# Masking weights on VectorE, rolling two engines' main work into loops, and two loads in flight, in a conditioned residual channel mix

## The chip, the cores and the metric

The kernel runs on one core of a Trainium2 chip. The metric is the device time of one execution in microseconds (us). The profile is one further execution of the same program, read by the hardware profiler. TensorE (PE) multiplies matrices into PSUM; VectorE (DVE), ScalarE (ACT) and GpSimd (POOL) do elementwise work, GpSimd without access to PSUM; SyncE (SP) and ScalarE issue the DMAs between HBM and the on-chip SBUF.

## The reference

All data are float32. `x` is 128 samples of 64 channels by 1024 positions (32 MB). A small network turns each sample's condition into eight attention weights, which mix eight 64x64 channel matrices and eight bias vectors; the sample is multiplied with its own mixed matrix and added to itself.

```python
h = gelu(cond_128 @ W0 + b0)                 # 128 x 128
h = gelu(h @ W1 + b1)
att = softmax(h @ W2 + b2)                   # 128 x 8
agg_w = einsum('bk,koi->boi', att, weight)   # 128 x 64 x 64
agg_b = att @ bias_k                         # 128 x 64
out = x + einsum('boi,bih->boh', agg_w, x) + agg_b[:, :, None]
```

## The kernel before

**Head.** The small network runs once, in some 14 us, across PE, DVE and ACT. PE then mixes the weights for all samples at once (L329) and DVE transposes the result into the tile `blocks` (L270, L273); L279 adds the identity to the diagonal places, so that the residual comes out of the same product. It does this in two instructions, for the first 8 quads (`SOON`) and for the other 24, each adding one to `blocks_ready`.

**Tiling.** Four samples are a quad (32 quads) and two quads an eighth (the code says EIGHTS, 16 of them); an eighth is 2 MB of `x`. `ring` in SBUF has ten slots, each for one eighth. An eighth is loaded into its slot, its result overwrites it there, and it is stored from there. SP issues the loads (`sync_program`): ten without any wait, the others each behind the store that frees its slot. ACT issues the stores (L224).

**One quad.** GpSimd writes two staged copies: `stage_blocks` (L175) multiplies the quad's 128x128 weight block by the masks `sample_mask`, one instruction for each of two sample positions, into `staged_blocks`; `stage_x` (L169) copies the quad's `x` from the ring into `staged_x`, 128x2048. Both tiles have two places (`PAIR`), used by turns. PE then does 16 matmuls (L345, in a loop of 16 iterations with two quads each) into half of PSUM and adds one to `multiplied`. DVE (L286) writes the two "straight" quarters from PSUM to the ring with the bias added, ACT (L219) the two "crossed" ones. Before PE begins quad g+2 it waits for four semaphores: `x_staged`, `blocks_staged`, and `straight_free` and `crossed_free` of quad g, since that quad's PSUM half is used again. GpSimd waits for `multiplied` of quad g before it writes the staged tiles of quad g+2.

Apart from PE's loop every engine's program is unrolled, so its instructions stand in the order of the Python loops.

Of the kernel before, what the change touches and what calls it, by code (L numbers as in the profile page):

```python
# [5 lines left out]
def cond_resid_kernel(nc, x, cond, w0, b0, w1, b1, w2, b2, weight, bias_k, out):  # L6

    fp32 = mybir.dt.float32
    ALU = mybir.AluOpType
# [13 lines left out]
    SLOTS = 10  # L23
# [5 lines left out]
    SOON = 8  # L29
    assert TG * TO * C == 2 * BANK and 2 * TR == NB and PAIR * 2 * HB == NB  # L30
# [8 lines left out]
    with ctx:  # L39
# [3 lines left out]
        def sem(name):  # L43
            return ctx.enter_context(nc.semaphore(name))
# [49 lines left out]
        x_in = [sem(f"x_in{k}") for k in range(SLOTS)]  # L94
# [55 lines left out]

        def gpsimd_program(pool):
# [10 lines left out]
            def stage_x(g):  # L162
                if g == 0:
                    pool.wait_ge(first_quad_in, 16)
                else:
                    pool.wait_ge(x_in[g // 2 % SLOTS], 16 * (g // 2 // SLOTS + 1))
                if g >= PAIR:
                    pool.wait_ge(multiplied, g - PAIR + 1)
                nc.gpsimd.tensor_copy(staged_x[:, g % PAIR, :, :], ring[:, g // 2 % SLOTS, g % 2, :, :]).then_inc(x_staged, 1)  # L169

            def stage_blocks(g):
                if g >= PAIR:
                    pool.wait_ge(multiplied, g - PAIR + 1)
                for u in range(2):
                    last = nc.gpsimd.tensor_scalar(staged_blocks[:, g % PAIR, :, :, u, :].rearrange("p a e q -> p (a e) q"),  # L175
                                                   blocks[:, g, :, :, :].rearrange("p a e q -> p (a e) q"),
                                                   sample_mask[:, u:u + 1], None, ALU.mult)
                last.then_inc(blocks_staged, 1)
# [3 lines left out]
            for g in range(PAIR):  # L182
                stage_x(g)
            pool.wait_ge(samples_ready, 1)
            pool.wait_ge(blocks_ready, 1)
            for g in range(PAIR):
                stage_blocks(g)
            for g in range(PAIR, QUADS):
                if g == SOON:
                    pool.wait_ge(blocks_ready, 2)  # L190
                stage_blocks(g)
                stage_x(g)
# [35 lines left out]
        def vector_program(dve):  # L228
# [46 lines left out]

            dve.wait_ge(eyes_ready, 1)
            for few in (slice(0, SOON), slice(SOON, QUADS)):
                same = blocks[:, few, :, :, :].rearrange("p n i r q -> p n (i r) q")[:, :, 0:4:3, :]
# [101 lines left out]
```

## Time and profile before

| | us |
|---|---|
| median of 3 runs | 164.57 (164.48 to 164.73) |
| the profiled execution's own time | 164.92 |
| its span, first to last instruction | 163.4 |
| PE busy | 122.7 |
| GpSimd busy | 99.1 |
| DVE busy | 95.7 |
| ACT busy | 74.5 |
| last PE matmul | 140.0 |
| last store issued | 142.7 |

The span leaves out 1.5 us of the profiled execution's time. The busy times are for the whole span. The DMA share is the mean over the core's 16 DMA engines; queue q1 carries what SP issues (the loads of `x` and two weight matrices), q10 what ACT issues (the stores and the other small inputs).

### The profile page before, as it was taken

The page shows a single profiled execution, that of the slowest core. Times are in us where ns is not written, and L with a number is a line of the kernel's source. Part 1 is how long each engine was busy: PE and PEld are TensorE (multiplying, and loading weights), DVE is VectorE, ACT ScalarE, POOL GpSimd, SP SyncE. Part 2 cuts the span into 40 slices and gives each one's busy share as a digit, 9 for nine tenths or more (in the row PEclk, how much of TensorE's full clock was granted, in tenths as well). Part 3 has the DMA queues.
Part 4 walks back from the last instruction along what each step waited for, and adds up shares of the span by engine and source line. Part 5 has one row for each costly group of instructions (what it writes and reads, how often), then busy time and mean ns, then how long its engine had stood idle before and what let it go on. Part 6 is the DMA issues. An engine that isn't in the chain of part 4 may idle for free.

```text
span 163.4 us, 1633 instructions
## 1 busy us (share of the span) xinstructions
PE 122.7 (75%) x562; PEld 60.9 (37%) x562; DVE 95.7 (59%) x88; ACT 74.5 (46%) x70; POOL 99.1 (61%) x104
## 2 busy tenths in 40 slices
PE   0469304999999999999999999999999999200000
PEld 0246202444444454444545444444545454000000
DVE  2016992077776677776777766777767777600000
ACT  0350000066765666655676655767556666500000
POOL 1016208088888788888888887888888883000000
PEclk9999955699999999999999999999999999955555
DMA  5999999999999999999999999999999999999995
GB/s 167 398 392 423 423 425 421 417 423 421 425 431 427 425 429 427 425 423 427 431 425 429 427 423 429 431 423 429 431 421 429 433 421 429 431 423 429 431 425 213
DMA packets 9465, 67.47 MB, mean 413 GB/s; under 512 B 756, under 2 KB 1270, under 8 KB 1270
## 3 DMA queue, kind: packets, MB, share of 16 engines
q1 hardware_dynamic: 4656, 33.63, 49.8%
q10 hardware_dynamic: 4806, 33.82, 49.1%
q14 instruction: 3, 0.02, 0.0%
HBM read 33.89 MB, written 33.55 MB: 413 GB/s over the span
## 4 chain that ended last, share of the span: by engine, by line
PE 73%; DVE 7%; DMA 3%; POOL 2%; ACT 1%; issue 1%; DVEq 0%; POOLq 0%
PE psum L345 69%; DMA cond_sb<-in_cond_dram 3%; DVE blocks L270 2%; DVE blocks L273 2%; DVE ring L286 2%; POOL staged_blocks L175 2%; PE psum L329 1%; ACT L209 1%; PE psum L315 1%; PE psum L303 0%; PE psum L299 0%; PE psum L297 0%; PE psum L301 0%; DVE blocks L279 0%; PE psum L310 0%
## 5 line engine op out<-in xcount | busy, mean ns | idle before, releaser
L345 PE MATMUL psum<-staged_x,staged_blocks 64*128 64x512 f32 x512 | 113.0, 601 | 9.1 <-POOL staged_blocks L175 9.1
L286 DVE TENSOR_SCALAR ring<-psum,bias_mixed 64x1024 f32<-64x1024 f32 x64 | 82.1, 1283 | 34.9 <-PE psum L345 34.4
L219 ACT ACTIVATE ring<-psum,bias_mixed 64x1024 f32<-64x1024 f32 x64 | 71.0, 1110 | 59.6 <-PE psum L345 59.2
L345 PEld LDWEIGHTS psum<-staged_x,staged_blocks 64*128 64x128 f32 x512 | 54.2, 190 | 67.7 <-issue 67.7
L169 POOL COPY staged_x<-ring 128x2048 f32<-128x2048 f32 x32 | 60.4, 1889 | 2.1 <-DVE att_blocks L254 2.1
L175 POOL TENSOR_SCALAR staged_blocks<-blocks,sample_mask 128x128 f32<-128x128 f32 x64 | 39.1, 623 | 24.6 <-PE psum L345 17.8
L158 POOL COPY bias_wide<-bias_sets 8x128 f32<-8x128 f32 x2 | 0.5, 281 | 9.6 <-DMA bias_sets<-in_L_cond_bias_k_dram 9.6
L293 PE MATMUL psum<-identity,cond_sb 128*128 128x128 f32 x1 | 0.5, 477 | 6.3 <-DMA cond_sb<-in_cond_dram 6.3
L329 PE MATMUL psum<-wsets,att_blocks 32*128 32x256 f32 x32 | 4.1, 631 | 0.0
L270 DVE STREAM_TRANSPOSE blocks<-psum 128x1024 f32<-128x1024 f32 x2 | 3.7, 1910 | 0.2 <-PE psum L329 0.2
L273 DVE STREAM_TRANSPOSE blocks<-psum 128x1024 f32<-128x1024 f32 x2 | 3.6, 1865 | 0.0
L204 ACT ACT_TABLE_LOAD x1 | 1.3, 1283 | 4.2 <-issue 4.2
L329 PEld LDWEIGHTS psum<-wsets,att_blocks 32*128 32x128 f32 x32 | 2.7, 321 | 0.8 <-DVE bias_mixed L264 0.7
L240 DVE COPY cond_t<-psum 128x128 f32<-128x128 f32 x1 | 0.3, 292 | 4.6 <-PE psum L293 4.6
L293 PEld LDWEIGHTS psum<-identity,cond_sb 128*128 128x128 f32 x1 | 0.2, 183 | 6.3 <-DMA cond_sb<-in_cond_dram 6.3
L279 DVE TENSOR_TENSOR blocks<-blocks,eyes 128x512 f32<-128x512 f32 (+1 forms) x2 | 2.4, 1222 | 0.1
L243 DVE TENSOR_REDUCE neg_max<-psum 128x1 f32<-128x8 f32 x1 | 0.2, 168 | 3.6 <-PE psum L307 3.6
L264 DVE COPY bias_mixed<-psum 32x32 f32<-32x32 f32 x8 | 1.5, 187 | 0.8 <-PE psum L315 0.7
L310 PE MATMUL psum<-identity,att 128*128 128x128 f32 x1 | 0.5, 474 | 1.5 <-DVE att L248 1.5
L204 ACT ACTIVATE h_t<-psum 128x128 f32<-128x128 f32 x1 | 0.3, 278 | 2.8 <-PE psum L299 2.8
L315 PE MATMUL psum<-att_t,bias_wide 8*128 8x128 f32 x4 | 1.2, 456 | 0.4 <-DVE att_t L252 0.4
L209 ACT ACT_TABLE_LOAD x1 | 1.3, 1283 | 0.0
(31 smaller groups left out, 12.6 us busy)
## 6 DMA issues: line engine op xcount, KB each, us to landing
out_dram<-ring ACTq DMA_DIRECT2D x16, 2048.0 KB, 26.4
ring<-in_x_dram SPq DMA_DIRECT2D x15, 2048.0 KB, 23.2
ring<-in_x_dram SPq DMA_DIRECT2D x2, 1024.0 KB, 6.3
wsets<-in_L_cond_weight_dram ACTq DMA_DIRECT2D x1, 128.0 KB, 8.5
cond_sb<-in_cond_dram ACTq DMA_DIRECT2D x1, 64.0 KB, 5.5
w_sb<-in_L_cond_W_dram SPq DMA_DIRECT2D x1, 64.0 KB
w_sb<-in_L_cond_W_dram ACTq DMA_DIRECT2D x1, 64.0 KB
b_sb<-in_L_cond_b_dram ACTq DMA_DIRECT2D x2, 0.5 KB
```

Source lines behind the costliest of these rows:

```text
L169: nc.gpsimd.tensor_copy(staged_x[:, g % PAIR, :, :], ring[:, g // 2 % SLOTS, g % 2, :, :]).then_inc(x_staged, 1)
L175: last = nc.gpsimd.tensor_scalar(staged_blocks[:, g % PAIR, :, :, u, :].rearrange("p a e q -> p (a e) q"), blocks[:, g, :, :, :].rearrange ...
L204: nc.scalar.activation(h1_t[:], h1_ps, ACT.Gelu).then_inc(h1_ready, 1)
L209: nc.scalar.activation(exps[:], logits_ps, ACT.Exp, bias=neg_max[:], accum_out=exp_sum[:]).then_inc(exps_ready, 1)
L219: last = nc.scalar.activation(place(g, i, 1 - i), out_row(g, i, 1 - i), ACT.Identity, bias=bias_mixed[half(1 - i), 1, g:g + 1])
L270: nc.vector.transpose(block_places(0, ri), mixed_weights(0, ri)).then_inc(transposed, 1)
L273: nc.vector.transpose(block_places(1, ri), mixed_weights(1, ri)).then_inc(transposed, 1)
L279: nc.vector.tensor_tensor(out=same, in0=same, in1=eyes[:].unsqueeze(1).unsqueeze(1) .to_broadcast([P, few.stop - few.start, 2, Q]), op=ALU ...
L286: last = nc.vector.tensor_scalar(place(g, i, i), out_row(g, i, i), bias_mixed[half(i), 0, g:g + 1], None, ALU.add)
L315: last = nc.tensor.matmul(bias_ps[:, r, :], bias_wide[:, r, :, :].rearrange("k t q -> k (t q)"), att_t[:], start=True, stop=True)
L329: last = nc.tensor.matmul(psum[:, k * TO * C:(k + 1) * TO * C], att_blocks[rows, g, :, :].rearrange("p w n -> p (w n)"), wsets[rows, :], s ...
L345: last = nc.tensor.matmul(psum[:, k * H + b * BANK:k * H + (b + 1) * BANK], staged_blocks[half(i), p, ri, :, :, :].rearrange("p e u q -> p ...
```

## The change

1. **Masks.** `stage_blocks` moves from GpSimd to DVE. For the first two quads it stands between the two additions of the identity; after that DVE does it in each quad, once `multiplied` of quad g has come, for quad g+2, ahead of the two writes into the ring. In the last two quads it stages blocks that nobody reads.
2. **Loops.** GpSimd's copies from the fifth on run in a loop of 7 iterations with 4 copies each; DVE's quads in a loop of 16 iterations with 2 quads each. Addresses and awaited counts are now worked out from the loop's register.
3. **Loads.** The ten semaphores `x_in` become two, for even and odd eighths. So that each has one load in flight at most, SP issues load n only when load n-2 has landed, and, as before, when its slot has been stored.

PE's and ACT's programs are the same. The core of the diff:

```diff
@@ sync_program
             for n in range(EIGHTS):
+                if n >= WAYS:
+                    sp.wait_ge(x_in[n % WAYS], 16 * (n // WAYS))
                 if n >= SLOTS:
                     sp.wait_ge(stored[n % SLOTS], 16 * (n // SLOTS))
@@
-                    sp.dma_start(slot(n), x_eights[n]).then_inc(x_in[n % SLOTS], 16)
+                    sp.dma_start(slot(n), x_eights[n]).then_inc(x_in[n % WAYS], 16)
@@ gpsimd_program
-            for g in range(PAIR, QUADS):
-                if g == SOON:
-                    pool.wait_ge(blocks_ready, 2)
-                stage_blocks(g)
-                stage_x(g)
+            with pool.Fori(0, EIGHTS // WAYS - 1) as m:
+                for e in range(WAYS):
+                    pool.wait_ge(x_in[e], 16 * m + 2 * 16)
+                    for j in range(2):
+                        pool.wait_ge(multiplied, 2 * WAYS * m + 2 * WAYS + 2 * e + j - PAIR + 1)
+                        stage_x(j, (WAYS * m + WAYS + e) % SLOTS)
@@ vector_program
-            for g in range(QUADS):
-                dve.wait_ge(multiplied, g + 1)
-                for i in range(2):
-                    last = nc.vector.tensor_scalar(place(g, i, i), out_row(g, i, i), bias_mixed[half(i), 0, g:g + 1], None,
-                                                   ALU.add)
-                last.then_inc(straight_free, 1)
+            with dve.Fori(0, EIGHTS) as m:
+                for j in range(2):
+                    dve.wait_ge(multiplied, 2 * m + j + 1)
+                    stage_blocks(j, (2 * m + j + PAIR) % QUADS)
+                    for i in range(2):
+                        last = nc.vector.tensor_scalar(ring[half(i), bass.ds(m % SLOTS, 1), j, i, :].rearrange("p n h -> p (n h)"),
+                                                       out_row(j, i, i), bias_mixed[half(i), 0, bass.ds(2 * m + j, 1)], None,
+                                                       ALU.add)
+                    last.then_inc(straight_free, 1)
```

On DVE, at the end of the head and in the quads, stood before (L279 adds the identity, L286 writes the ring):

```order
16 L279 TENSOR_TENSOR blocks<-blocks,eyes 128x8x2x32 [waits transposed,eyes_ready]
17 L279 TENSOR_TENSOR blocks<-blocks,eyes 128x24x2x32
18 L286 TENSOR_SCALAR ring<-psum,bias_mixed 64x1024 [waits multiplied,bias_ready]
19 L286 TENSOR_SCALAR ring<-psum,bias_mixed 64x1024
20 L286 TENSOR_SCALAR ring<-psum,bias_mixed 64x1024 [waits multiplied]
21 L286 TENSOR_SCALAR ring<-psum,bias_mixed 64x1024
```

and now (L286 is the identity, L272 the mask, L297 the ring; ISA rows do register arithmetic):

```order
16 L286 TENSOR_TENSOR blocks<-blocks,eyes 128x8x2x32 [waits transposed,eyes_ready]
17 L272 TENSOR_SCALAR staged_blocks<-blocks,sample_mask 128x4x32 [waits blocks_ready,samples_ready]
18 L272 TENSOR_SCALAR staged_blocks<-blocks,sample_mask 128x4x32 x3
19 L286 TENSOR_TENSOR blocks<-blocks,eyes 128x24x2x32
20 L292 UNCONDITIONAL_BRANCH [waits blocks_ready,bias_ready]
21 L292 ISA
22 L272 ISA [waits multiplied]
23 L272 TENSOR_SCALAR staged_blocks<-blocks,sample_mask 128x4x32 x2
24 L297 ISA
25 L297 TENSOR_SCALAR ring<-psum,bias_mixed 64x1024
26 L297 ISA
27 L297 TENSOR_SCALAR ring<-psum,bias_mixed 64x1024
```

Two mask instructions now stand between each wait for `multiplied` and the ring writes that free PSUM.

On GpSimd, for the third and the fourth quad, stood before:

```order
14 L175 TENSOR_SCALAR staged_blocks<-blocks,sample_mask 128x4x32 [waits multiplied]
15 L175 TENSOR_SCALAR staged_blocks<-blocks,sample_mask 128x4x32
16 L169 COPY staged_x<-ring 128x2048 [waits multiplied,x_in1]
17 L175 TENSOR_SCALAR staged_blocks<-blocks,sample_mask 128x4x32 [waits multiplied]
18 L175 TENSOR_SCALAR staged_blocks<-blocks,sample_mask 128x4x32
19 L169 COPY staged_x<-ring 128x2048 [waits multiplied,x_in1]
```

and now, with the first half of the loop that follows:

```order
12 L168 COPY staged_x<-ring 128x2048 [waits multiplied,x_in1]
13 L168 COPY staged_x<-ring 128x2048 [waits multiplied]
14 L181 UNCONDITIONAL_BRANCH
15 L181 ISA
16 L185 ISA [waits x_in0]
17 L168 ISA [waits multiplied]
18 L168 COPY staged_x<-ring 128x2048
19 L185 REGISTER_ALU
20 L168 ISA [waits multiplied]
21 L168 COPY staged_x<-ring 128x2048
```

The copy now comes right behind GpSimd's wait for `multiplied`, the same event for which DVE waits ahead of its masks.

## Rows read from the trace of the kernel before

**Rows 1.** The page: span, DMA share in tenths and rate in 40 slices
```profile
span 163.4 us, 1633 instructions
...
DMA  5999999999999999999999999999999999999995
GB/s 167 398 392 423 423 425 421 417 423 421 425 431 427 425 429 427 425 423 427 431 425 429 427 423 429 431 423 429 431 421 429 433 421 429 431 423 429 431 425 213
```

**Rows 2.** Four stretches: start:end, length, busy us by engine, clock, DMA share, GB/s
```profile
38.80:126.00 87.20, 87.20 (x405) 41.82 (x402) 64.14 (x50) 55.49 (x50) 75.88 (x76) 1.00 1.01 427
126.00:142.70 16.70, 14.01 (x66) 6.59 (x64) 12.82 (x10) 11.10 (x10) 9.05 (x9) 1.00 1.01 429
142.70:163.40 20.70, 0.00 (x0) 0.00 (x0) 0.00 (x0) 0.00 (x0) 0.00 (x0) 0.53 0.91 385
...
27.00:33.00 6.00, 6.00 (x20) 2.82 (x22) 0.18 (x1) 0.26 (x1) 1.08 (x3) 0.66 1.00 418
```

**Rows 3.** DMA issues of the stores (tile out_dram) and queues from 126 us on
```profile
L224 ACTq DMA_DIRECT2D out_dram<-ring x16: 373/378/425, 38.8 to 142.7; - x16
...
DMA to landing us min/median/max: 13.8/26.4/34.9
...
q10 hardware_dynamic: 1976, 15.14, 95.7%
```

**Rows 4.** The page's costliest groups: busy, mean ns of one, idle time before, its releaser
```profile
L345 PE MATMUL psum<-staged_x,staged_blocks 64*128 64x512 f32 x512 | 113.0, 601 | 9.1 <-POOL staged_blocks L175 9.1
L286 DVE TENSOR_SCALAR ring<-psum,bias_mixed 64x1024 f32<-64x1024 f32 x64 | 82.1, 1283 | 34.9 <-PE psum L345 34.4
...
L175 POOL TENSOR_SCALAR staged_blocks<-blocks,sample_mask 128x128 f32<-128x128 f32 x64 | 39.1, 623 | 24.6 <-PE psum L345 17.8
```

**Rows 5.** Timeline of three engines: start, length, engine, instructions [idle before, releaser]
```profile
23.32 2.36 DVE L279 TENSOR_TENSOR blocks<-blocks,eyes 128x512 f32<-128x512 f32 x2
24.20 3.69 POOL L175 TENSOR_SCALAR staged_blocks<-blocks,sample_mask 128x128 f32<-128x128 f32 x4 [6.79 <-DVE blocks L279]
26.96 18.29 PE L345 MATMUL psum<-staged_x,staged_blocks 64*128 64x512 f32 x74 [9.14 <-POOL staged_blocks L175]
...
32.82 2.58 DVE L286 TENSOR_SCALAR ring<-psum,bias_mixed 64x1024 f32<-64x1024 f32 x2 [7.15 <-PE psum L345]
36.18 2.58 DVE L286 TENSOR_SCALAR ring<-psum,bias_mixed 64x1024 f32<-64x1024 f32 x2 [0.77 <-PE psum L345]
39.66 2.58 DVE L286 TENSOR_SCALAR ring<-psum,bias_mixed 64x1024 f32<-64x1024 f32 x2 [0.91 <-PE psum L345]
...
36.24 1.18 POOL L175 TENSOR_SCALAR staged_blocks<-blocks,sample_mask 128x128 f32<-128x128 f32 x2 [0.42 <-PE psum L345]
37.37 1.89 POOL L169 COPY staged_x<-ring 128x2048 f32<-128x2048 f32 x1
```

**Rows 6.** GpSimd's masks by tile: ns min/median/max, first and last start
```profile
L175 POOL TENSOR_SCALAR staged_blocks<-blocks,sample_mask x64: 597/602/1956, 24.2 to 133.8; 128x128 f32<-128x128 f32 x64
```

**Rows 7.** Groups kept apart by shape: busy us, mean ns of one
```profile
L279 DVE TENSOR_TENSOR blocks<-blocks,eyes 128x1536 f32<-128x1536 f32 x1 | 1.8, 1751 | 0.0
...
L279 DVE TENSOR_TENSOR blocks<-blocks,eyes 128x512 f32<-128x512 f32 x1 | 0.7, 693 | 0.1
...
L248 DVE TENSOR_SCALAR att<-exps,inv_sum 128x128 f32<-128x128 f32 x1 | 0.3, 286 | 0.0
```

**Rows 8.** Timeline of PE's weight loads, at a quad's end and within a quad
```profile
42.01 0.22 PEld L345 LDWEIGHTS psum<-staged_x,staged_blocks 64*128 64x128 f32 x2 [0.21 <-issue]
42.81 0.33 PEld L345 LDWEIGHTS psum<-staged_x,staged_blocks 64*128 64x128 f32 x4 [0.58 <-issue]
```

**Rows 9.** Tile ring, all DMAs; then SP's timeline: loads 10 and 11
```profile
DMA to landing us min/median/max: 5.3/23.4/44.4
...
52.58 0.37 SPq L149 DMA_DIRECT2D ring<-in_x_dram  x1
...
62.53 0.37 SPq L149 DMA_DIRECT2D ring<-in_x_dram  x1
```

More of the change, by code:

```diff
@@ L29, in cond_resid_kernel @@
     SOON = 8
+    WAYS = 2
     assert TG * TO * C == 2 * BANK and 2 * TR == NB and PAIR * 2 * HB == NB
@@ L93, in cond_resid_kernel @@
         wsets_in, bias_sets_in = sem("wsets_in"), sem("bias_sets_in")
-        x_in = [sem(f"x_in{k}") for k in range(SLOTS)]
+        x_in = [sem(f"x_in{k}") for k in range(WAYS)]
         first_quad_in = sem("first_quad_in")
@@ L160, in gpsimd_program @@
             last.then_inc(bias_widened, 1)
[L162 to L178, printed above, removed]
@@ L181, in gpsimd_program, with stage_x @@
-            pool.wait_ge(att_blocked, 1)
-            for g in range(PAIR):
-                stage_x(g)
-            pool.wait_ge(samples_ready, 1)
-            pool.wait_ge(blocks_ready, 1)
-            for g in range(PAIR):
-                stage_blocks(g)
-            for g in range(PAIR, QUADS):
-                if g == SOON:
-                    pool.wait_ge(blocks_ready, 2)
-                stage_blocks(g)
-                stage_x(g)
+            def stage_x(j, k):
+                nc.gpsimd.tensor_copy(staged_x[:, j, :, :].rearrange("p r h -> p (r h)"),
+                                      ring[:, bass.ds(k, 1), j, :, :].rearrange("p n r h -> p (n r h)")).then_inc(x_staged, 1)
@@ new lines, in gpsimd_program @@
+            pool.wait_ge(att_blocked, 1)
+            pool.wait_ge(first_quad_in, 16)
+            stage_x(0, 0)
+            pool.wait_ge(x_in[0], 16)
+            stage_x(1, 0)
+            pool.wait_ge(x_in[1], 16)
+            for j in range(2):
+                pool.wait_ge(multiplied, j + 1)
+                stage_x(j, 1)
+            with pool.Fori(0, EIGHTS // WAYS - 1) as m:
[4 more added lines that the diff above has]
+                        stage_x(j, (WAYS * m + WAYS + e) % SLOTS)
@@ L274, in vector_program, with stage_blocks @@
             dve.wait_ge(transposed, 4).then_inc(straight_free, PAIR)
+            def stage_blocks(p, g):
+                for u in range(2):
+                    last = nc.vector.tensor_scalar(staged_blocks[:, p, :, :, u, :].rearrange("p a e q -> p (a e) q"),
+                                                   blocks[:, bass.ds(g, 1), :, :, :].rearrange("p n a e q -> p (n a e) q"),
+                                                   sample_mask[:, u:u + 1], None, ALU.mult)
+                last.then_inc(blocks_staged, 1)
             dve.wait_ge(eyes_ready, 1)
             for few in (slice(0, SOON), slice(SOON, QUADS)):
+                if few.start == SOON:
+                    dve.wait_ge(samples_ready, 1)
+                    dve.wait_ge(blocks_ready, 1)
+                    for p in range(PAIR):
+                        stage_blocks(p, p)
                 same = blocks[:, few, :, :, :].rearrange("p n i r q -> p n (i r) q")[:, :, 0:4:3, :]
@@ L282, in vector_program @@
             dve.wait_ge(bias_ready, 1)
-            for g in range(QUADS):
-                dve.wait_ge(multiplied, g + 1)
-                for i in range(2):
-                    last = nc.vector.tensor_scalar(place(g, i, i), out_row(g, i, i), bias_mixed[half(i), 0, g:g + 1], None,
-                                                   ALU.add)
-                last.then_inc(straight_free, 1)
+            dve.wait_ge(blocks_ready, 2)
+            with dve.Fori(0, EIGHTS) as m:
+                for j in range(2):
+                    dve.wait_ge(multiplied, 2 * m + j + 1)
[5 more added lines that the diff above has]
+                    last.then_inc(straight_free, 1)
         def tensor_program(pe):
```

## The prediction

> **What bounds the kernel now.** I read the page's 40 slices first. The DMA row stands at nine tenths or more from the second slice to the last but one, at 390 to 433 GB/s [rows 1]. The windows say it by stage: 427 GB/s between 38.8 and 126 us, 429 until 142.7, and a DMA share of 1.01 in both [rows 2]. So the DMA engines are the bound of the whole program, and as long as they have work the span is that of 67.5 MB and stays at 163.4 us.
>
> The chain of waits names PE instead, for 69% of the span. That is the chain that issued the last store, not what this store then waited for. ACT issues it at 142.7 us and after that no engine is busy for 20.7 us [rows 2, 3]. From 126 us on only the stores' queue moves anything, 15.14 MB [rows 3]: 7.2 stores of 2.10 MB, while only three are still issued in that time. The stores are queued up, and 13.8 to 34.9 us pass between issue and landing [rows 3].
>
> How late may compute be? One store takes 2.10 MB / 428 GB/s = 4.9 us. A store that meets an empty queue takes this and a latency. The shortest landing of the trace is a first 1 MB load with 5.3 us [rows 9], of which 2.5 are its bytes at 422 GB/s, so 2.8 us of latency at most and 0.4 (the issue itself, [rows 3]) at least: 5.3 to 7.7 us for a lone store, and I take the middle, 6.5. The last store can then be issued at 163.4 - 6.5 = 156.9 us without moving the end, 14.2 us later than now. That is 0.95 us for each of the 15 eighths that separate the first store from the last, or **0.47 us per quad on a period of 3.46** (36.18 to 39.66 is 3.48 us, and the next is 3.44) [rows 5]. With the earlier start found below it is 0.55. The question for every edit is whether it lengthens a quad's period beyond about 4.0 us.
>
> **The masks on VectorE.** They leave GpSimd 2 x 0.60 us per quad lighter [rows 6]; its 3.0 us per quad (36.24 to 39.26) were already hidden in 3.46 [rows 5]. They come to DVE ahead of the ring writes. Price of one: DVE has one instruction of the same size, kind and memories, att at L248, 286 ns [rows 7]. Two are 0.57 us; the upper bound is GpSimd's 0.60 each [rows 6], the lower is about 0.4 for two, if they overlap as short ones may. The path from a finished quad to its free PSUM half is now 2.58 us [rows 5]; it becomes 0.57 + 2.58 = 3.15, and register arithmetic behind the wait adds something. PE's own loop has waits and register instructions at a quad's end, and its weight loads pause 0.58 us there against 0.21 within a quad [rows 8], so 0 to 0.37 us; I take 0.1. With 3.25 us (3.05 to 3.6) against the 3.44 that PE needs for the other half, this fits or costs up to 0.2 us per quad, less than the 0.47. Taken alone, the move costs nothing.
>
> **What the masks meet there.** GpSimd's copy of `x`, 1.89 us [rows 5], now stands right behind GpSimd's wait for `multiplied`, and DVE's masks right behind DVE's. Both engines start within a tenth of a microsecond. The trace holds one meeting of this kind. GpSimd's first mask starts at 24.20 while DVE adds the identity from SBUF to SBUF (L279, 1.75 us, until 25.68), and it takes 1956 ns against 597 to 604 of the others [rows 5 to 7]: it ends 0.48 us after DVE's, so it stood still for the whole of DVE's instruction but for 0.12 us of its own start. DVE's took 1751 ns, the 693 of the small one and 1024 elements at 1.03 ns: it was not slowed. The two engines exclude each other on something, for whole instructions. The ring writes of L286 come from PSUM, and beside them GpSimd's work keeps its times, 602 and 1889 ns; they don't take it.
>
> Do the masks? At L286 DVE takes 1283 ns for 1024 elements [rows 4]; at 1.03 ns each, 128 elements would take 1283 - 896 x 1.03 = 360 ns. Att, from SBUF to SBUF, took 286, which is 64 elements less (294). So DVE read such an instruction two at a time, through a second path that the PSUM reader doesn't have, and that is the likely thing that GpSimd needs too. The Trainium skill says the same ("SBUF — State Buffer", Who interferes with whom): copies and tensor_scalar in DVE's two-port modes and GpSimd share one pair of ports, whoever issues first holds it for the whole instruction and the other blocks. The trace agrees where DVE is first (the 1956 ns); the other order no row shows. By that rule the sum is the one below if GpSimd is first, and nothing if DVE is.
>
> The cost of a meeting therefore lies between 0 (DVE gets in first, with both masks, and GpSimd's copy moves back by 0.57, to 2.5 us after the quad's end, hidden in 3.44) and the length of the copy. GpSimd gets in when it is quicker, or between the two masks. In the old program its first instruction starts 0.06 us behind DVE's after the same event (36.18 and 36.24) [rows 5], but DVE now has five register operations behind its wait, GpSimd three in every second quad. It is close; with two openings per quad I hold the copy to be the likelier first, and take the full length, as the one meeting in the trace stopped GpSimd for the full length.
>
> **The sum with the copy first.** From the end of quad g: 0.1 to GpSimd's start, 1.89 for the copy, less 0.12 of overlap, 0.57 masks, 2.58 ring writes, 0.1 to PE: 5.12 us, and then PE's 3.44 for quad g+2. While DVE is held, quad g+1 runs through, and DVE is behind for it too, so two quads take 8.56 us in place of 6.92. The first matmul moves up: L279's first part ends at 24.0, two masks on DVE until 24.6, PE at 24.7 in place of 26.96 [rows 5]. Quad 0 takes 5.8 us (26.96 to 32.8, at a mean granted clock of 0.66 in its stretch [rows 2], 1.2 GHz for part of it and then 2.4) and ends at 30.5, quad 1 at 33.9; GpSimd's next copy holds the ports until 35.8, then 0.57 + 2.58: the first store is issued at 39.0 (38.8 before). Fifteen times 8.56 later, at 167.4, comes the last. All other bytes would be moved by 158.5, so it meets an empty queue and lands at 167.4 + 6.5 = 173.9. Outside the span lie 1.5 us, and the median lies 0.35 below the profiled execution: **175.1 us, 6% slower**. With masks of 0.4 for two and a lone store of 5.3 it is 171.3, with 0.3 us more of register work and 7.7 for the store 178.5.
>
> **Loads two at a time.** Until 38.8 us only loads run, and any idle time of the DMA engines counts in full. SP waits for load n-2, while load n-1 has 4.9 us of bytes ahead; an issue takes 0.4 and the latency at most 2.8 [rows 3, 9], so 1.7 us remain. The same holds with stores beside, where a load takes 9.8 us. From load 10 on nothing changes: it was issued at 52.6, load 11 at 62.5, behind stores that land 9.9 us apart [rows 9], and load n-2 has landed at about that time. Cost 0; the upper bound is 0.3 us at each of seven boundaries, 2 us. What is queued behind SP's waits is only further loads.
>
> **The loops.** A loop's branch costs DVE or GpSimd time in which they wait for PE, if DVE isn't the bound; for DVE in the slow case it is within the 0.1 to 0.37 us above. The masks that DVE makes in vain for quads 32 and 33 add 0.57 us ahead of the last ring writes, part of the 8.56.
>
> **The rivals.**
> - *No contention that counts*: DVE is first, or its masks don't take the ports. The period stays 3.44 to 3.6, the last store is issued by 144 us and the end doesn't move: 164.5 us (164.25 to 164.9). For it: the closeness of the start, and that no row shows DVE waiting for GpSimd. Against: two openings in every quad.
> - *Slower by another way*: DVE itself is the bound. With masks at GpSimd's 0.60 and 0.37 of registers it needs 1.2 + 2.58 + 0.37 = 4.15 us; above the point of 4.0 this costs 0.15 x 30 = 4.5 us, 169. Bubbles between loads would give 165 to 166.6. Or copy and masks collide in only some quads: a period of 4.1 gives 167 to 168.
> - *Faster*: until 38.8 us loads alone run, at 417 to 425 GB/s, in place of 427 [rows 1, 2]. Stores that start earlier, or a shallower queue of loads, could win back up to 1.2% of those 38 us, 0.45 us: 164.1. Nothing in the rows says that they do.
>
> **How the numbers follow.** Copy first: 0.48. No contention: 0.38. Slower otherwise: 0.08. Faster: 0.06. A measurement of this kernel can tell about 0.2%, 0.33 us, from no change. Faster 0.06, same 0.38, slower 0.56. The likeliest case's own range is 171 to 178.5; since the second has more than 0.2, the range reaches down to 164.3, and up to 178, which leaves out the ends of both.
>
> **What would show it.** If I am right, the masks on DVE, or one of each two, have a mean near 1 to 2 us in place of 0.29, PE waits for DVE (not GpSimd) about 1.6 us per two quads, the DMA share falls below nine tenths after 126 us, and the last store is issued near 167 and lands 6.5 us later. If the rival is, GpSimd's copies are at 1.9 to 2.5 us and the masks at 0.3, the last store is issued near 141 to 144, and the slices of DMA look as before. Gaps in the slices before 38.8 us would show the loads' window at fault. A DVE that is busy without a stretched mask and a quad's period above 4 us would make register work the cause.

## The result, and the profile after

The changed kernel takes **181.20 us**, the median of 5 runs (180.76 to 181.82), beside 164.63 (164.48 to 164.93) of the kernel before in the same session: a ratio of 1.1006 [1.098, 1.1032]. The profiled execution took 180.76 us, 1.46 more than its span. Forecast were 175.1 us and a range of 164.3 to 178.0. The sign and the place came as written; the amount did not, and the time lies above the range. The ratios below leave out one execution, of the kernel with two loads in flight and DVE's loop, which took 276.64 us in place of 164.6 to 165.4; no trace says why.

First the page of the kernel after: span, DMA share and rate and TensorE's granted clock in 40 slices, and the chain of waits by engine.

```profile
span 179.3 us, 1836 instructions
...
PEclk9999858999999999999969999999999999999995
DMA  6999999999999999999999999999994929292948
GB/s 193 385 411 422 426 419 424 420 424 424 430 426 428 431 422 431 428 426 430 426 428 430 426 426 431 422 431 430 424 430 208 380 88 380 88 380 88 380 205 351
...
PE 40%; DVE 31%; issue 18%; DMA 3%; DVEq 2%; ACT 1%; ACTq 0%
```

Read the DMA row against [rows 1]. Up to slice 30 (134 us) it is the same row but for the first slice. Then it alternates between 9 and 2: each store finds an empty queue, is moved alone, and the DMA engines wait for the next. Up to there the program is bound by DMA, and from there on by compute. In the chain of waits DVE has appeared with 31%. The windows say the same, with the columns of [rows 2]:

```profile
38.30:126.00 87.70, 69.88 (x307) 32.93 (x304) 76.88 (x76) 43.49 (x40) 37.25 (x20) 0.98 1.01 427
126.00:172.80 46.80, 35.69 (x160) 16.96 (x160) 41.70 (x45) 23.07 (x21) 15.85 (x9) 1.00 0.66 277
172.80:179.30 6.50, 0.00 (x0) 0.00 (x0) 0.00 (x0) 0.00 (x0) 0.00 (x0) 0.64 0.78 323
80.00:89.00 9.00, 7.14 (x34) 3.39 (x35) 8.07 (x9) 4.47 (x5) 3.83 (x3) 1.00 1.01 427
89.00:93.00 4.00, 4.00 (x12) 2.01 (x14) 2.93 (x4) 0.30 (x1) 0.09 (x1) 0.57 1.01 426
```

Before 126 us PE was busy for 87.2 of 87.2 us [rows 2]; now it is for 69.9 of 87.7, while the DMA engines still move 427 GB/s. So for more than a hundred microseconds the loss is there and costs nothing. It shows at the end: once the queue of stores is used up, each later quad moves the end.

The costliest groups, with the columns of [rows 4]:

```profile
L357 PE MATMUL psum<-staged_x,staged_blocks 64*128 64x512 f32 x512 | 117.5, 609 | 34.1 <-DVE ring L297 27.2
L168 POOL COPY staged_x<-ring 128x2048 f32 (+1 forms) x32 | 60.6, 1896 | 90.1 <-PE psum L357 68.1
L297 DVE TENSOR_SCALAR ring<-psum,bias_mixed 64x1024 f32 x64 | 82.1, 1283 | 1.5
L272 DVE TENSOR_SCALAR staged_blocks<-blocks,sample_mask 128x128 f32 (+1 forms) x68 | 45.4, 710 | 18.2 <-PE psum L357 17.6
```

The releaser of PE's idle time has changed: 9.1 us of waits for GpSimd's masks before [rows 4], 27.2 us of waits for DVE's ring writes now. The ring writes have kept their 1283 ns. The masks have a mean of 710 ns, where one of this size needs 0.28; a mean so far above the shortest instruction asks for the view by tile, which gives the least, the median and the greatest:

```profile
L272 DVE TENSOR_SCALAR staged_blocks<-blocks,sample_mask x68: 273/282/1994, 24.1 to 169.9; 128x128 f32 x64, 128x128 f32<-128x128 f32 x4
L168 POOL COPY staged_x<-ring x32: 1887/1896/1897, 13.7 to 160.6; 128x2048 f32 x28, 128x2048 f32<-128x2048 f32 x4
...
L218 ACTq DMA_DIRECT2D out_dram<-ring x16: 373/378/425, 38.3 to 172.8; - x16
...
DMA to landing us min/median/max: 6.4/14.7/19.5
```

Half of the masks take 0.28 us, and some take nearly 2. GpSimd's copy is never longer than 1897 ns: of the two, DVE is the one that stands still. The last store is issued at 172.8 and lands 6.5 us later; before, landing took 13.8 us or more [rows 3].

One cycle of two quads, as [rows 5] showed it of before:

```profile
65.71 2.23 ACT L213 ACTIVATE ring<-psum,bias_mixed 64x1024 f32<-64x1024 f32 x2 [3.30 <-PE psum L357]
65.90 2.17 DVE L272 TENSOR_SCALAR staged_blocks<-blocks,sample_mask 128x128 f32 x2 [0.81 <-PE psum L357]
65.90 1.90 POOL L168 COPY staged_x<-ring 128x2048 f32 x1 [3.70 <-DMA ring<-in_x_dram]
68.10 2.58 DVE L297 TENSOR_SCALAR ring<-psum,bias_mixed 64x1024 f32 x2
69.27 1.90 POOL L168 COPY staged_x<-ring 128x2048 f32 x1 [1.48 <-PE psum L357]
70.71 0.73 DVE L272 TENSOR_SCALAR staged_blocks<-blocks,sample_mask 128x128 f32 x2
70.93 4.56 PE L357 MATMUL psum<-staged_x,staged_blocks 64*128 64x512 f32 x20 [1.83 <-DVE ring L297]
71.47 2.58 DVE L297 TENSOR_SCALAR ring<-psum,bias_mixed 64x1024 f32 x2
74.67 1.11 ACT L213 ACTIVATE ring<-psum,bias_mixed 64x1024 f32<-64x1024 f32 x1 [3.30 <-PE psum L357]
74.86 1.98 DVE L272 TENSOR_SCALAR staged_blocks<-blocks,sample_mask 128x128 f32 x1 [0.81 <-PE psum L357]
```

A quad ends at 65.7 (ACT starts). At 65.90 the copy and the first mask start together; the mask takes until 0.08 us after the copy's end, the second until 0.2 later, and the ring writes of the finished quad start at 68.10; with no mask ahead of them they would start at some 65.85, 0.14 us behind ACT, as a run below shows. PE, which needs the PSUM half that they empty, stands for 1.83 us. The next quad ended at about 69.1, while DVE was writing; DVE comes to its masks at 70.71, when the copy has only 0.46 us left: the two masks take 0.73 us there, and nobody waits for the quarter of a microsecond more. So one meeting in two costs nearly the copy's full length. The cycle closes at 74.67: 8.96 us for two quads, 6.92 before.

### The profile page after: what moved, and what is told of

It reads as the page before. It is cut to its first block, busy times and chain, and to the rows that moved or that the text cites. A ratio compares the mean times of both kernels' runs of the same rounds, so it can differ in the third digit from the quotient of the medians.

```text
span 179.3 us, 1836 instructions
## 1 busy us (share of the span) xinstructions
PE 127.3 (71%) x562; PEld 62.2 (35%) x562; DVE 141.1 (79%) x156; ACT 74.5 (42%) x70; POOL 61.8 (34%) x40
## 4 chain that ended last, share of the span: by engine, by line
PE 40%; DVE 31%; issue 18%; DMA 3%; DVEq 2%; ACT 1%; ACTq 0%
PE psum L357 37%; DVE ring L297 22%; DVE staged_blocks L272 4%; DMA b_sb<-in_L_cond_b_dram 3%; DVE blocks L264 2%; DVE blocks L267 2%; DVEq L272 1%; PE psum L341 1%; DVEq L297 1%; ACT L203 1%; PE psum L327 1%; PE psum L309 0%; PE psum L315 0%; PE psum L311 0%; PE psum L313 0%
## 5 line engine op out<-in xcount | busy, mean ns | idle before, releaser
L357 PE MATMUL psum<-staged_x,staged_blocks 64*128 64x512 f32 x512 | 117.5, 609 | 34.1 <-DVE ring L297 27.2
L168 POOL COPY staged_x<-ring 128x2048 f32 (+1 forms) x32 | 60.6, 1896 | 90.1 <-PE psum L357 68.1
L357 PEld LDWEIGHTS psum<-staged_x,staged_blocks 64*128 64x128 f32 x512 | 55.4, 191 | 95.9 <-issue 95.9
L297 DVE TENSOR_SCALAR ring<-psum,bias_mixed 64x1024 f32 x64 | 82.1, 1283 | 1.5
L272 DVE TENSOR_SCALAR staged_blocks<-blocks,sample_mask 128x128 f32 (+1 forms) x68 | 45.4, 710 | 18.2 <-PE psum L357 17.6
L198 ACT ACT_TABLE_LOAD x1 | 1.3, 1283 | 4.2 <-issue 4.2
L286 DVE TENSOR_TENSOR blocks<-blocks,eyes 128x512 f32<-128x512 f32 (+1 forms) x2 | 2.4, 1222 | 0.1
L203 ACT ACT_TABLE_LOAD x1 | 1.3, 1283 | 0.0
```

The lines of the kernel that those rows point to most:

```text
L168: nc.gpsimd.tensor_copy(staged_x[:, j, :, :].rearrange("p r h -> p (r h)"), ring[:, bass.ds(k, 1), j, :, :].rearrange("p n r h -> p (n r h ...
L198: nc.scalar.activation(h1_t[:], h1_ps, ACT.Gelu).then_inc(h1_ready, 1)
L203: nc.scalar.activation(exps[:], logits_ps, ACT.Exp, bias=neg_max[:], accum_out=exp_sum[:]).then_inc(exps_ready, 1)
L272: last = nc.vector.tensor_scalar(staged_blocks[:, p, :, :, u, :].rearrange("p a e q -> p (a e) q"), blocks[:, bass.ds(g, 1), :, :, :].rear ...
L286: nc.vector.tensor_tensor(out=same, in0=same, in1=eyes[:].unsqueeze(1).unsqueeze(1) .to_broadcast([P, few.stop - few.start, 2, Q]), op=ALU ...
L297: last = nc.vector.tensor_scalar(ring[half(i), bass.ds(m % SLOTS, 1), j, i, :].rearrange("p n h -> p (n h)"), out_row(j, i, i), bias_mixed ...
```

## Experiments

The theory, which the expectations call the port theory: masks in which DVE reads two elements at a time, from SBUF to SBUF, and GpSimd's copy exclude each other, and the price is the copy's length once in two quads. The rivals: register and loop work on DVE, DVE's own 0.57 us of masks per quad, and bubbles between the loads. Each run below is set against runs of the kernel before on the same chip.

### The masks alone on VectorE, in an unrolled program

```diff
     (kernel before; GpSimd's stage_blocks is removed)
+            def stage_blocks(g):
+                for u in range(2):
+                    last = nc.vector.tensor_scalar(staged_blocks[:, g % PAIR, :, :, u, :]...,
+                                                   blocks[:, g, :, :, :]...,
+                                                   sample_mask[:, u:u + 1], None, ALU.mult)
+                last.then_inc(blocks_staged, 1)
...
             for g in range(QUADS):
                 dve.wait_ge(multiplied, g + 1)
+                if g + PAIR < QUADS:
+                    stage_blocks(g + PAIR)
```

> The kernel before with one part of the change: the masks move to VectorE, ahead of its ring writes, all in unrolled code, with ten load semaphores and ten loads queued. Port theory (VectorE's mask and GpSimd's copy, both released by the end of a quad, exclude each other): if the copy is still in first, the masks are stretched to some 1.9 us and the time is near that of the changed kernel, 177 to 181 us; without the register arithmetic VectorE may instead be first, and then 164.6 us with masks of 0.28 us. Loop theory (the loops' register arithmetic on VectorE makes the quad longer): 164.6 us, since there is no loop on it. Load theory (the window of two loads starves the DMA engines): 164.6 us.

Measured: 178.03 us, ratio 1.0806 [1.0779, 1.0833]; span 176.7, 8.7 us per eighth. The time goes up without a loop, without a register in any address and with the ten load semaphores of before. This run makes most of the change's loss, with one part of it. Its masks by tile, and one meeting:

```profile
L262 DVE TENSOR_SCALAR staged_blocks<-blocks,sample_mask x64: 272/286/1967, 24.2 to 160.7; 128x128 f32<-128x128 f32 x64
...
65.99 2.12 DVE L262 TENSOR_SCALAR staged_blocks<-blocks,sample_mask 128x128 f32<-128x128 f32 x2
66.06 1.96 POOL L169 COPY staged_x<-ring 128x2048 f32<-128x2048 f32 x1 [2.99 <-PE psum L344]
```

Here DVE starts 0.07 us ahead, and its first mask takes 286 ns: it wasn't held. The second, back to back with the first, takes 1915. The copy has got in between the two, which the prediction had named as the second opening. A mask that gets in first protects itself and not the one behind it. Four meetings, the last of them this one, go that way. In the cycles from 74.8 us on the copy is the one ahead, by 0.04 to 0.08 us, and the first mask is held:

```profile
70.75 1.46 DVE L262 TENSOR_SCALAR staged_blocks<-blocks,sample_mask 128x128 f32<-128x128 f32 x2
...
74.81 1.89 POOL L169 COPY staged_x<-ring 128x2048 f32<-128x2048 f32 x1 [2.87 <-PE psum L344]
74.86 1.92 DVE L262 TENSOR_SCALAR staged_blocks<-blocks,sample_mask 128x128 f32<-128x128 f32 x1
```

Two quads take 8.87 us here, and they are made up otherwise than in the changed kernel. The masks of both quads are stretched, to 2.12 and 1.46 us for two, DVE has no gap above 0.04 us from 65.99 to 74.82, and PE stops twice, for about 1.1 and 0.3 to 0.4 us.

The medians of this and the changed kernel are 3.2 us apart, the profiled executions' spans 2.6. The times at which the stores are issued share the 2.6 out: 1.7 are a fall of the granted clock (below) that this trace doesn't have, 1.2 are thirteen intervals of 8.96 against 8.87, 0.8 is the last one, 7.38 against 6.58, and 1.1 come off for the first store, 39.4 here and 38.3 there.

### Order: the ring writes first

```diff
     (changed kernel)
                     dve.wait_ge(multiplied, 2 * m + j + 1)
-                    stage_blocks(j, (2 * m + j + PAIR) % QUADS)
                     for i in range(2):
...
                     last.then_inc(straight_free, 1)
+                    stage_blocks(j, (2 * m + j + PAIR) % QUADS)
```

> The changed kernel with one thing in another order: in each quad VectorE writes the ring first and makes the masks for quad g+2 behind that. Same instructions, same loops, same loads. Port theory: GpSimd's copy (0.2 to 2.1 us after the quad's end) is over when the masks start at about 2.8, so the masks take 0.28 us each, PSUM is free at 2.8 and the masks are ready at 3.4 us, about when TensorE ends the other quad: period 3.45 to 3.6 us, last store issued by 146, 164.6 us. Loop theory and the theory that the masks' own time on VectorE is what costs: nothing is saved, about 181 us. Load theory: about 181 us.

Measured: 164.99 us, ratio 1.001 [0.9989, 1.0031]; the last store is issued at 146.0, an eighth takes 7.25 us. 16.2 of the 16.6 us are gone, with the same instructions, loops, registers and semaphores in another order. Masks by tile, and the timeline of one quad:

```profile
L272 DVE TENSOR_SCALAR staged_blocks<-blocks,sample_mask x68: 277/282/288, 24.2 to 146.2; 128x128 f32 x64, 128x128 f32<-128x128 f32 x4
...
60.10 1.90 POOL L168 COPY staged_x<-ring 128x2048 f32 x1 [1.99 <-PE psum L357]
60.12 2.58 DVE L296 TENSOR_SCALAR ring<-psum,bias_mixed 64x1024 f32 x2 [0.79 <-PE psum L357]
62.74 0.48 DVE L272 TENSOR_SCALAR staged_blocks<-blocks,sample_mask 128x128 f32 x2
```

The copy now runs beside the ring writes, which read PSUM and let it pass; it ends at 62.00, and the masks start at 62.74. No mask is longer than 288 ns. DVE's work per quad is unchanged, so neither the masks' own time nor register work was the cause. An eighth is still 0.3 us longer than before (6.92), and the slack hides that.

### Order: the copy behind the masks

```diff
     (changed kernel)
             for j in range(2):
-                pool.wait_ge(multiplied, j + 1)
+                pool.wait_ge(blocks_staged, j + PAIR + 1)
                 stage_x(j, 1)
...
-                        pool.wait_ge(multiplied, 2 * WAYS * m + 2 * WAYS + 2 * e + j - PAIR + 1)
+                        pool.wait_ge(blocks_staged, 2 * WAYS * m + 2 * WAYS + 2 * e + j + 1)
```

> The changed kernel with GpSimd's copy waiting for blocks_staged of its quad (VectorE's masks done) in place of multiplied; all else the same, the masks still ahead of the ring writes. Port theory: the masks have the ports alone, 0.28 us each, the copy runs from 0.8 to 2.8 us after the quad's end beside the ring writes and is not stretched, VectorE frees PSUM at 3.4 us: period 3.45 to 3.7 us, 164.6 us. Loop theory, or the masks' own time: 181 us, as VectorE has the same instructions in the same order.

Measured: 164.97 us, ratio 1.0012 [0.9992, 1.0033]; last store issued at 145.9. The masks stand ahead of the ring writes, as in the change, and DVE wins each meeting since GpSimd's copy waits for them:

```profile
62.68 0.48 DVE L272 TENSOR_SCALAR staged_blocks<-blocks,sample_mask 128x128 f32 x2 [0.45 <-PE psum L357]
63.32 1.89 POOL L168 COPY staged_x<-ring 128x2048 f32 x1 [1.59 <-DVE staged_blocks L272]
```

This is the rival of the prediction in which DVE gets in first, made true: two masks in 0.48 us, and a copy that is 0.6 us later, which nobody waits for. Its time, 165.0, is near the rival's 164.5.

### Dose: half of the copy

```diff
     (changed kernel; from the third quad on the copy takes the first 1024 of 2048 columns)
+            def stage_half(j, k):
+                nc.gpsimd.tensor_copy(staged_x[:, j, 0, :],
+                                      ring[:, bass.ds(k, 1), j, 0, :]...).then_inc(x_staged, 1)
...
-                stage_x(j, 1)
+                stage_half(j, 1)
...
-                        stage_x(j, (WAYS * m + WAYS + e) % SLOTS)
+                        stage_half(j, (WAYS * m + WAYS + e) % SLOTS)
```

> The changed kernel with GpSimd's copy cut to its first half (1024 of 2048 columns) from the third quad on; the second half of staged_x is left as it was, so the products are of other data. Port theory: the copy takes about 1.0 us in place of 1.9, the stretched mask about 1.1 in place of 1.98, two quads take 8.96 - 0.9 = 8.1 us, the last store is issued near 159 and the time is about 167 us. Loop or load theory: GpSimd's copy is off the path, 181 us.

Measured: 166.98 us, ratio 1.0141 [1.0108, 1.0173]; span 165.1. If masks wait for whole instructions of GpSimd, a shorter copy must shorten them by as much:

```profile
L276 DVE TENSOR_SCALAR staged_blocks<-blocks,sample_mask x68: 272/281/1140, 24.1 to 155.8; 128x128 f32 x64, 128x128 f32<-128x128 f32 x4
L173 POOL COPY staged_x<-ring x30: 1042/1042/1043, 30.5 to 147.3; 128x1024 f32 x28, 128x1024 f32<-128x1024 f32 x2
L222 ACTq DMA_DIRECT2D out_dram<-ring x16: 373/378/425, 37.8 to 158.7; - x16
```

The copy is 0.85 us shorter (1896 to 1042) and the longest mask 0.85 (1994 to 1140). This run also places the point where the slack ends, since it lies just past it: the last store is issued at 158.7 and the span is 165.1. An end at 163.4 leads back by the same 6.4 us to 157.0, and the prediction had 156.9.

### The other parts, without the masks

```diff
     (kernel before: two loads at a time on two semaphores, nothing else)
-        x_in = [sem(f"x_in{k}") for k in range(SLOTS)]
+        x_in = [sem(f"x_in{k}") for k in range(WAYS)]
...
             for n in range(EIGHTS):
+                if n >= WAYS:
+                    sp.wait_ge(x_in[n % WAYS], 16 * (n // WAYS))
...
```

> The kernel before with one part of the change: two loads in flight on two semaphores; masks on GpSimd, all unrolled. Port theory: no meeting of mask and copy, 164.6 us. Load theory: the change's loss, or part of it, is here; up to 2 us were allowed for gaps between loads, 165 to 166.6.

Measured: 164.73 us in 12 runs, ratio 0.9995 [0.9981, 1.0009], span 163.3. The second of these runs adds DVE's main work as a loop:

```diff
     (the kernel above, with DVE's loop of the changed kernel, GpSimd as before)
-            for g in range(QUADS):
-                dve.wait_ge(multiplied, g + 1)
...
+            with dve.Fori(0, EIGHTS) as m:
+                for j in range(2):
+                    dve.wait_ge(multiplied, 2 * m + j + 1)
...
```

> As loads_only, and VectorE's quads in the loop of 16 iterations with register arithmetic; the masks stay on GpSimd, which stays unrolled. Port theory: VectorE's ring writes start some 0.15 us later after each quad and end at 2.75 us, still ahead of 3.44: 164.6 us. Loop theory: slower, up to 181 us.

Measured: 164.94 us, ratio 1.001 [0.9996, 1.0023]. In its timeline DVE's ring writes start 0.14 us behind ACT's (58.10 and 58.24), where without the loop they start at the same time:

```profile
58.10 2.23 ACT L222 ACTIVATE ring<-psum,bias_mixed 64x1024 f32<-64x1024 f32 x2 [1.20 <-PE psum L350]
...
58.24 2.58 DVE L290 TENSOR_SCALAR ring<-psum,bias_mixed 64x1024 f32 x2 [0.80 <-PE psum L350]
```

That is what a loop adds here at a quad's end, about 0.1 to 0.2 us on DVE, and it is hidden. Neither the loads nor DVE's loop costs anything that can be measured. GpSimd's loop was not run by itself; the two orders above keep it, and stand at 165.0.

### Masks on ScalarE

```diff
     (changed kernel; DVE makes only the first two pairs of masks)
                     act.wait_ge(multiplied, g + 1)
+                    if g + PAIR < QUADS:
+                        for u in range(2):
+                            last = nc.scalar.activation(staged_blocks[:, g % PAIR, :, :, u, :]...,
+                                                        blocks[:, g + PAIR, :, :, :]...,
+                                                        ACT.Identity, scale=sample_mask[:, u:u + 1])
+                        last.then_inc(blocks_staged, 1)
```

> The changed kernel with the masks from the third quad on made by ScalarE, ahead of its ring writes, as activations with the mask as scale. Port theory: GpSimd's copy and ScalarE don't exclude each other; ScalarE has 2 masks of about 0.3 us and 2.23 us of ring writes in 3.44 us, so the quad's period stays and the time is 164.6 us. If any engine's masks beside the copy are held up (and not only VectorE's), they would be near 1.9 us and the time 178 us or more.

Measured: 164.92 us, ratio 1.0003 [0.9989, 1.0017]; last store issued at 140.3, 6.85 us per eighth, the shortest of all these kernels.

```profile
L216 ACT ACTIVATE staged_blocks<-blocks,sample_mask x60: 385/394/403, 31.1 to 131.0; 128x128 f32<-128x128 f32 x60
...
L168 POOL COPY staged_x<-ring x32: 1884/1893/1895, 13.7 to 130.8; 128x2048 f32 x28, 128x2048 f32<-128x2048 f32 x4
```

The same masks between the same tiles, beside the same copy, on another engine: neither is stretched. The copy starts some 0.15 us behind the first mask, so the second lies beside it, as in the masks alone. So the tiles and their addresses are not what the two compete for; it is something that DVE and GpSimd have in common. And 2.4 us of earlier last store are worth nothing, as the slack argument says.

### One mask, and masks of an odd shape

Two more runs ask what decides the meeting. In the first only mask 0 is made from the third quad on, so nothing stands behind it for the copy to catch.

```diff
     (the masks alone on VectorE, as in the first experiment)
                 if g + PAIR < QUADS:
-                    stage_blocks(g + PAIR)
+                    q = g + PAIR
+                    nc.vector.tensor_scalar(staged_blocks[:, q % PAIR, :, :, 0, :]...,
+                                            blocks[:, q, :, :, :]...,
+                                            sample_mask[:, 0:1], None, ALU.mult).then_inc(blocks_staged, 1)
```

> masks_only with the second of the two masks left out in each quad from the third on (its half of staged_blocks keeps an old quad's values, so the products are of other data). There VectorE's first mask started 0.07 us ahead of GpSimd's copy and took 286 ns, the copy came in between the two masks and the second was stretched to 1.9 us. Port theory with two openings: with the first mask alone no opening is left, the copy waits 0.1 to 0.2 us, the quad's period is 3.44 us and the time 164.7 us. If GpSimd gets in first in any case: the mask is stretched to 1.9 us and the time is 175 to 178 us. Mere length of VectorE's work (one mask of 0.28 us less) would give no more than 2 x 0.28 us of 8.87 per two quads, some 174 us.

Measured: 164.62 us, ratio 0.9999 [0.9987, 1.0011]; last store issued at 142.4.

```profile
L284 DVE TENSOR_SCALAR staged_blocks<-blocks,sample_mask x30: 285/286/1966, 31.2 to 132.9; 128x128 f32<-128x128 f32 x30
L169 POOL COPY staged_x<-ring x32: 1884/1942/1945, 13.6 to 133.0; 128x2048 f32<-128x2048 f32 x32
...
60.39 0.29 DVE L284 TENSOR_SCALAR staged_blocks<-blocks,sample_mask 128x128 f32<-128x128 f32 x1 [0.53 <-PE psum L347]
60.49 1.94 POOL L169 COPY staged_x<-ring 128x2048 f32<-128x2048 f32 x1 [1.49 <-PE psum L347]
```

The mask is 0.10 us ahead and keeps its 0.286 us; now it is the copy that is stretched, by 0.05 us (1942 ns against 1893). The first two masks of the run were caught (1966 and 908 ns), all others were not, and the kernel recovered. The exclusion works in both directions, and a lead of 0.1 us decides it.

In the second the masks cover three of the four groups, 96 elements of 128: the destination then has three rows of 32.

```diff
     (changed kernel)
-                    stage_blocks(j, (2 * m + j + PAIR) % QUADS)
+                    for u in range(2):
+                        last = nc.vector.tensor_scalar(staged_blocks[:, j, :, :, u, :]...[:, 0:3, :],
+                                                       blocks[:, bass.ds((2 * m + j + PAIR) % QUADS, 1), :, :, :]
+                                                       ...[:, 0:3, :],
+                                                       sample_mask[:, u:u + 1], None, ALU.mult)
+                    last.then_inc(blocks_staged, 1)
```

> The changed kernel with each mask of the loop cut from 4 groups of 32 elements to 3 (the fourth group keeps old values, so the products are of other data). The output then has an odd outermost size, 3, and the input 96 elements in a row; a mask that VectorE reads two elements at a time has 48 steps, one that it reads singly 96, 32 more than the full mask now has. Port theory, if the odd size makes VectorE read singly by one path: the masks take 280 + 32 x 1.04 = 0.31 us each, beside the copy, none is stretched, and the time is 164.9 us. If VectorE still reads two at a time: 0.26 us or less where alone, stretched to 1.9 us beside the copy, and 180 us. If length of work counts and not ports: 180 us with masks of any kind.

Measured: 165.04 us, ratio 1.0021 [1.0009, 1.0033]; last store issued at 148.1.

```profile
L296 DVE TENSOR_SCALAR staged_blocks<-blocks,sample_mask x64: 301/308/314, 31.5 to 145.1; 128x96 f32 x64
...
60.66 0.53 DVE L296 TENSOR_SCALAR staged_blocks<-blocks,sample_mask 128x96 f32 x2 [0.61 <-PE psum L362]
60.66 1.89 POOL L168 COPY staged_x<-ring 128x2048 f32 x1 [1.93 <-PE psum L362]
```

Three quarters of the elements take longer than all of them (308 ns against 282). That is what one element at a time gives: 96 steps in place of 64 are 32 more, at 1.03 ns each [rows 7] some 315 ns. And now both engines start at 60.66, the tie that cost 1.7 us in the changed kernel, and nothing is held. So, among instructions with one source, it is the reading two at a time that the copy excludes. The Trainium skill gives the condition for it ("VectorE: DVE Perf Modes", What auto-detection actually checks): a single source and the destination in SBUF, with outermost sizes both even or equal. The trace agrees with the odd destination, three rows of 32; that the source is one run of 96, and so not equal to it, is read from the edit and stands in no row.

## Why the prediction was right and wrong, point by point

**What bounds the kernel, and the slack.** Right. The last store was said to have until 156.9 us; the half copy puts that point at 157.0. That it came out to 0.1 us is in part luck: the lone store's 6.5 us was the middle of 5.3 to 7.7, with no row for the middle, and measured 6.4 to 6.5. The eight kernels that issue their last store earlier, the one before among them, have spans of 162.8 to 163.7 us wherever it falls between 140.3 and 148.1 us; in the three that issue it later, at 158.7, 170.2 and 172.8, the end moves with it.

**The masks' own price.** Right: 0.28 us for one was 0.286 in the prediction. Two in a row take 0.48 us where nothing meets them, a little less than the 0.57 of the sum. Register work is 0.19 us from the quad's end to DVE's start, against 0.1 taken.

**The meeting.** Right in mechanism and in place, and near in length. Two masks took 2.17 us where they take 0.48 with nothing beside them, so the copy held DVE for 1.69 us, its own 1.90 less 0.21; the prediction had 1.77, and once in two quads. The prediction rested on one row, in which GpSimd had waited; that the other order exists was inferred, and the masks alone, the two orders and the half copy show it. That row was also of another kind: L279 adds two tensors, both in SBUF, at 1.03 ns per element, so DVE didn't read a single source two at a time there. The step from it to the masks was a guess that the runs bore out. Of the two openings that made the copy the likelier first, the changed kernel used only the one at the first mask; the opening between the masks shows in four meetings of the masks alone. The Trainium skill's rule ("SBUF — State Buffer", Who interferes with whom), that whoever issues first holds the pair for the whole instruction, agrees with the runs in both directions: with the mask 0.10 us ahead the copy waited 0.05, with the copy 0.05 us ahead (the masks alone at 74.81) the mask waited 1.64. Who is first can't be read from the starts when they are close. In the changed kernel they are 65.90 and 65.90, and DVE waited; it waited even with its start 0.02 us ahead:

```profile
38.98 1.99 DVE L272 TENSOR_SCALAR staged_blocks<-blocks,sample_mask 128x128 f32 x1 [0.69 <-PE psum L357]
39.00 1.90 POOL L168 COPY staged_x<-ring 128x2048 f32 x1 [3.60 <-DMA ring<-in_x_dram]
```

**The sum: the step that failed.** The prediction wrote "0.1 to PE: 5.12 us, and then PE's 3.44 for quad g+2". Against the timeline of the cycle from 65.71 to 74.67:

| step | predicted, us | measured, us |
|---|---|---|
| quad's end to copy and mask | 0.1 | 0.19 |
| copy, less the overlap, and masks | 2.34 | 2.20 |
| ring writes | 2.58 | 2.58 |
| ring writes' end to PE | 0.1 | 0.25 |
| PE's quad | 3.44 | 3.74 |
| two quads | 8.56 | 8.96 |

The sizes of the collision cancel to 0.05 us. The 0.45 is in PE's part. The half copy closes with the same terms: 0.19 + 1.35 + 2.58 + 0.25 + 3.74 is 8.11 us, the distance between its stores. 3.44 us is the distance from one quad's end to the next in a PE that never stops; a quad that PE starts from standstill took 3.74 to its end, and the timeline has 3.70 for 16 matmuls that stand alone, here in the unrolled kernel with masks on VectorE:

```profile
66.21 3.70 PE L344 MATMUL psum<-staged_x,staged_blocks 64*128 64x512 f32 x16 [0.28 <-DVE ring L285]
```

The likely reason is that a single matmul lasts 0.59 us while they follow each other at 3.44 / 16 = 0.215: while PE runs, each hides most of its length behind the next ones, and the last ones before a stop don't. That is worked out from rows in which the matmuls' ends are modelled, and no run took it apart.

The 6.1 us between 175.1 and 181.2 then come together as follows. From the first store's issue to the last passed 134.5 us (38.3 to 172.8) in place of 128.4. Thirteen intervals of 8.96 are 5.2 us more than 8.56 gives. One interval of 10.70 (from the store at 92.0 us to the one at 102.7) adds 2.1. The last, of 7.38, takes 1.2 back, since GpSimd has no copy left for DVE to meet (the last starts at 160.6): the masks made in vain for quads 32 and 33, which the prediction charged in full, are not held by any. That makes 6.1. The first store was 0.7 us earlier than forecast (38.3 against 39.0), and its landing the 6.5 that had been taken. So the span is 5.4 us above the forecast 173.9. The rest, 0.8 us, is the median: it was taken 0.35 us below the profiled execution, after the kernel before, and lies 0.44 above it.

**The clock.** Not in the sum at all. The interval of 10.70 us is the stretch in which the granted clock of the window from 89 to 93 us is 0.57, 1.2 GHz for most of it and then 2.4 again. In the 9 us before it PE was busy for 7.14. The forecast said that PE would stand for about 1.6 us per two quads and didn't ask what the clock does then. Beyond an interval of 8.96 the fall cost 1.7 us. Why it came in this cycle and in no other is open, and so is whether each of the five executions had it: only the profiled one, with a mean granted clock of 0.958, shows where the clock fell, and the two with the highest mean, 0.971, were the longest, at 181.65 and 181.82 us.

**The range.** The likeliest case's upper end took in larger register work and a longer store, both of which came small, and neither PE's restart nor the clock. Its sum was also too small by its own terms: 0.3 us in each of fifteen intervals and 1.2 for the store are 5.7 on 175.1, which is 180.8 and not 178.5. Even that stays below 181.20. The restart and the clock could only add: a PE that stops is never faster than one that doesn't.

**Loads and loops.** Right: 0.9995 and 1.001, with intervals that hold 1. **What would show it.** The masks near 2 us, the DMA share below nine tenths and the landing of 6.5 us came; PE's waits were 1.83 us where 1.6 was written, and the last store was issued at 172.8 in place of 167.

**A better version.** None of these kernels beats the kernel before. Two orders, the ring writes first or the copy behind the masks, give the change back its loss and keep its loops and two semaphores, at 165.0; the masks on ScalarE do it at 164.9. More can't be had from compute, as long as 67.5 MB move at 427 GB/s.

## What to carry to other kernels

Before work is moved to an engine, ask whom its instructions exclude there, and in which order both are released: two instructions that wait for the same event can meet every time, and one wait that orders them can be worth more than the work moved. Price such a meeting by the length of the instruction that holds the other one up, and check the price with a shorter one. And when a sum makes an engine stop that never stopped before, its period in steady state is no longer its price: take the time from standstill to the end of the work, and leave room in the range for its clock.

## What the runs showed of the hardware that was not expected

- Back-to-back instructions don't hold what they share with GpSimd. With DVE 0.07 us ahead, the first mask took 286 ns, the waiting copy got in, and the second took 1915.
- At a tie in the profile's starts (65.90 for both) DVE waited, and also with a lead of 0.02 us (38.98); with a lead of 0.07 to 0.10 us it did not.
- A form with fewer elements took longer as an instruction (308 ns for 96, 282 for 128) and far cheaper in its place: 165.04 us against 181.20, though a quarter of the masks' work is left out there.
- The granted clock fell to half in a program in which PE was busy for 7.1 of 9 us, and cost 1.7 us once in the profiled execution. In the unrolled kernel with masks on VectorE, where PE was busy for 7.5 of 9 us, it didn't fall.
